# Two value passes for the 65 keys of a head group's last tile, their four parts stacked in the rows of the array

### What does this kernel compute?

```python
def _L0_xattn_ref(latents, context, Wq, Wk, Wv, Wo):
    ...
    hidden = jnp.concatenate([context, latents], axis=1)
    q = (latents @ Wq.T).reshape(b, q_len, H, HD)
    k = (hidden @ Wk.T).reshape(b, s_len, KV, HD)
    v = (hidden @ Wv.T).reshape(b, s_len, KV, HD)
    ...
    scores = jnp.einsum('bkgqd,bksd->bkgqs', q, k) * scale
    attn = jax.nn.softmax(scores.astype(jnp.float32), axis=-1).astype(q.dtype)
    out = jnp.einsum('bkgqs,bksd->bkgqd', attn, v)
    ...
    return out @ Wo.T
x = x + _L0_xattn_ref(_layernorm(x, axis=-1), ctx_4096, Wq, Wk, Wv, Wo)
x = x + _L0_ffn_ref(_layernorm(x, axis=-1), W_gate, b_gate, W_e, b_e)
```

### What was edited?

For the last tile of each head group, the value product is two matmuls per half in place of three. The first has, in the 128 rows of the array, the high values of keys 0 to 63 twice, against the remainders of their probabilities (rows 0 to 63) and their rounded probabilities (rows 64 to 127). The second has 97 rows: the low values of those keys against the rounded probabilities, and key 64 with its high value, its low value and its remainder in rows 64, 65 and 96. To lay this out, ScalarE writes a third exponential (64 rows, to partitions 64 to 127), and VectorE makes a second subtraction of one row. The last value tile of the projections is copied by four ScalarE operations in place of one and split by two subtractions in place of one. The odd last column of a chunk is written by one more small operation on ScalarE and one on VectorE. In the output stage, two semaphores of ScalarE are merged into one, not shown here.

```diff
+    PAIRED = P // 2
+    ONE_HI, ONE_LO = PAIRED + 1, 3 * P // 4
+    assert TILES[-1][1] == PAIRED + 1 and SE == S + 1 and CHUNKS[-1][1] % P == PAIRED + 1
...
+        def paired(b, g, whole):
+
+            return b * (KV + 1) + g // NTL + (2 if g == NG - 1 and whole else 1)
...
+                    pool.wait_ge(ones_set, 3)
+                    nc.gpsimd.memset(v_lo[PAIRED:ONE_LO, NTL - 1, :, :].bitcast(F32), 0.0).then_inc(ones_set, 1)
+                    pool.wait_ge(ones_set, 4)
+                    nc.gpsimd.memset(v_lo[ONE_LO:ONE_LO + 1, NTL - 1, :, HD:R].bitcast(F32), 1.0).then_inc(ones_set, 1)
+                    pool.wait_ge(ones_set, 5)
+                    nc.gpsimd.memset(v_lo[PAIRED:ONE_HI + 1, NTL - 1, :, HD:R].bitcast(F32), 1.0).then_inc(ones_set, 1)
+                    pool.wait_ge(ones_set, 6)
+                    nc.gpsimd.memset(v_lo[PAIRED:ONE_HI, NTL - 1, :, HD:R].bitcast(F32), 0.0).then_inc(ones_set, 1)
+                    pool.wait_ge(ones_set, 7)
...
-                w = even(CHUNKS[c][1])
+                w = CHUNKS[c][1]
 
                 for n, part in enumerate(h_parts(c)):
                     if c < 2:
 
                         act.wait_ge(pv_done, CREDIT + b * NG - (2 - n if c == 0 else 0))
+                    if w % 2:
+                        nc.scalar.activation(h_at(0, c)[:, part, w:w + 1], h_raw[:, c % 2, part, w - 1:w], ACT.Copy)
                     nc.scalar.activation(h_at(0, c)[:, part, 0:w], h_raw[:, c % 2, part, 0:w], ACT.Copy).then_inc(h_hi_done, 1)
...
+                    elif is_last(i):
+                        v_ps = pr_ps[n % NB][:, 0:KVD].rearrange("p (k d) -> p k d", k=KV)
+                        act.wait_ge(ones_set, 7)
+                        nc.scalar.activation(v_hi[0:PAIRED, i, :, 0:HD], v_ps[0:PAIRED], ACT.Copy)
+                        nc.scalar.activation(v_lo[PAIRED:ONE_HI + 1, i, :, 0:HD], v_ps[PAIRED:ONE_HI + 1], ACT.Copy)
+                        nc.scalar.activation(v_hi[PAIRED:P, i, :, 0:HD], v_ps[0:PAIRED], ACT.Copy)
+                        nc.scalar.activation(v_lo[ONE_LO:ONE_LO + 1, i, :, 0:HD], v_ps[PAIRED:ONE_HI], ACT.Copy).then_inc(pr_hi_done, 2)
                     else:
                         m = TILES[i][1]
                         nc.scalar.activation(v_hi[0:m, i, :, 0:HD], pr_ps[n % NB][0:m, 0:KVD].rearrange("p (k d) -> p k d", k=KV),
...
-                m = TILES[g % NTL][1]
+                t = g % NTL
+                m = ONE_HI + 1 if is_last(t) else P
...
                 s_in = s_ps[0:m, g % 2, :, :].rearrange("p a n -> p (a n)")
 
                 for cols, whole in column_parts(g):
+                    if is_last(t):
+                        nc.scalar.activation(p_at(1, g)[PAIRED:P, cols], s_in[0:PAIRED, cols], ACT.Exp, scale=SCALE).then_inc(paired_done, 1)
                     nc.scalar.activation(p_at(0, g)[0:m, cols], s_in[:, cols], ACT.Exp, scale=SCALE)
+                    if is_last(t):
+                        act.wait_ge(paired_done, paired(b, g, whole))
                     nc.scalar.activation(s_in[:, cols], s_in[:, cols], ACT.Exp, scale=SCALE).then_inc(
                         exp_done if whole else exp_half_done, 1)
...
-                w = even(CHUNKS[c][1])
+                w = CHUNKS[c][1]
                 for n, part in enumerate(h_parts(c)):
                     dve.wait_ge(h_hi_done, b * (NCH + 1) + (1 + n if c == 0 else c + 2))
+                    if w % 2:
+                        nc.vector.tensor_tensor(h_at(1, c)[:, part, w:w + 1], h_raw[:, c % 2, part, w - 1:w], h_at(0, c)[:, part, w - 1:w],
+                                                ALU.subtract)
                     nc.vector.tensor_tensor(h_at(1, c)[:, part, 0:w], h_raw[:, c % 2, part, 0:w], h_at(0, c)[:, part, 0:w],
                                             ALU.subtract).then_inc(h_split, 1)
...
             def split_p(b, g):
-                m = TILES[g % NTL][1]
-                full = s_ps[0:m, g % 2, :, :].rearrange("p a n -> p (a n)")
+                m = PAIRED if is_last(g % NTL) else P
+                full = s_ps[:, g % 2, :, :].rearrange("p a n -> p (a n)")
                 for cols, whole in column_parts(g):
                     if whole:
                         dve.wait_ge(exp_done, b * NG + g + 1)
                     else:
                         dve.wait_ge(exp_half_done, halves(b, g))
-                    nc.vector.tensor_tensor(p_at(1, g)[0:m, cols], full[:, cols], p_at(0, g)[0:m, cols],
+                    if is_last(g % NTL):
+                        nc.vector.tensor_tensor(p_at(0, g)[ONE_LO:ONE_LO + 1, cols], full[PAIRED:ONE_HI, cols],
+                                                p_at(0, g)[PAIRED:ONE_HI, cols], ALU.subtract)
+                    nc.vector.tensor_tensor(p_at(1, g)[0:m, cols], full[0:m, cols], p_at(0, g)[0:m, cols],
                                             ALU.subtract).then_inc(p_split if whole else p_half_split, 1)
...
-                    m = TILES[i][1]
+                    m = PAIRED if is_last(i) else P
                     dve.wait_ge(pr_hi_done, projected(b, n + 1))
+                    if is_last(i):
+                        nc.vector.tensor_tensor(v_lo[PAIRED:ONE_HI, i, :, 0:HD],
+                                                pr_ps[n % NB][PAIRED:ONE_HI, 0:KVD].rearrange("p (k d) -> p k d", k=KV),
+                                                v_lo[PAIRED:ONE_HI, i, :, 0:HD], ALU.subtract)
                     nc.vector.tensor_tensor(v_lo[0:m, i, :, 0:HD], pr_ps[n % NB][0:m, 0:KVD].rearrange("p (k d) -> p k d", k=KV),
                                             v_hi[0:m, i, :, 0:HD], ALU.subtract).then_inc(pr_split, 2)
...
                 kv, t = divmod(g, NTL)
                 s0, m = TILES[t]
+                m = even(m)
                 keys = slice(s0, s0 + m)
                 cols = slice(half * BANK, (half + 1) * BANK)
...
             def values(g, half):
                 kv, t = divmod(g, NTL)
-                m = TILES[t][1]
                 cols = slice(half * BANK, (half + 1) * BANK)
-                pairs = three_passes(v_hi[0:m, t, kv, :], v_lo[0:m, t, kv, :], p_at(0, g)[0:m, cols], p_at(1, g)[0:m, cols])
+                if is_last(t):
+                    pairs = ((v_hi[:, t, kv, :], p_at(1, g)[:, cols]),
+                             (v_lo[0:ONE_LO + 1, t, kv, :], p_at(0, g)[0:ONE_LO + 1, cols]))
+                else:
+                    pairs = three_passes(v_hi[:, t, kv, :], v_lo[:, t, kv, :], p_at(0, g)[:, cols], p_at(1, g)[:, cols])
                 for n, (stationary, moving) in enumerate(pairs):
                     last = nc.tensor.matmul(o_ps[0:R, half, :], stationary, moving,
-                                            start=(t == 0 and n == 0), stop=(t == NTL - 1 and n == 2))
+                                            start=(t == 0 and n == 0), stop=(is_last(t) and n == 1))
                 return last
```

More of the change, by code:

```diff
@@ L445, in attention @@
         exp_half_done = sem("a_exp_half_done")
+        paired_done = sem("a_paired_done")
         p_split = sem("a_p_split")
@@ L533, in even, with is_last @@
             return w + w % 2
+        def is_last(t):
+            return t == NTL - 1
         H_PARTS_AHEAD = sum(len(h_parts(c)) for c in range(H_AHEAD))
@@ L961, in project @@
                     else:
-                        m = TILES[i][1]
+                        m = even(TILES[i][1])
                         at = i % (CW // P) * P
@@ L1191, in output_and_routed_experts @@
         var_eps_done = sem("o_var_eps_done")
-        std_done = sem("o_std_done")
+        std_and_id_done = sem("o_std_and_id_done")
         rstd_done = sem("o_rstd_done")
@@ L1195, in output_and_routed_experts @@
         pads_set = sem("o_pads_set")
-        id_done = sem("o_id_done")
         x2_turned = sem("o_x2_turned")
@@ L1281, in place_rows @@
                 pool.wait_ge(xn_done, n + 1)
-                pool.wait_ge(id_done, n + 1)
+                pool.wait_ge(std_and_id_done, 2 * (n + 1))
                 pool.wait_ge(slots_done, n + 1)
@@ L1470, in _ @@
                 act.wait_ge(var_eps_done, i + 1)
-                nc.scalar.activation(std[:, i:i + 1], var_eps[:, i:i + 1], ACT.Sqrt).then_inc(std_done, 1)
+                nc.scalar.activation(std[:, i:i + 1], var_eps[:, i:i + 1], ACT.Sqrt).then_inc(std_and_id_done, 1)
                 if i == 0:
@@ L1476, in _ @@
                     act.wait_ge(rows_placed[i % RING], 32 * (i // RING))
-                nc.scalar.activation(xs[:, i % RING, D:D + 1], token_ids[:, i:i + 1], ACT.Copy).then_inc(id_done, 1)
+                nc.scalar.activation(xs[:, i % RING, D:D + 1], token_ids[:, i:i + 1], ACT.Copy).then_inc(std_and_id_done, 1)
                 for k in FIRST_HALVES[i]:
@@ L1560, in normalize @@
                     split_x(0)
-                dve.wait_ge(std_done, i + 1)
+                dve.wait_ge(std_and_id_done, 2 * i + 1)
```

### Where does the old version spend its time?

How to read it: one execution, slowest core, us unless ns; L and a number is a source line. 1 busy time by engine, 2 the same in 40 slices (tenths; PEclk the granted TensorE clock), 3 DMA queues, 4 the chain that set the end, 5 groups by cost and what they waited for, 6 DMA issues and landing times. The chain is left out here.

```text
span 1324.3 us, 15965 instructions
## 1 busy us (share of the span) xinstructions
PE 1275.9 (96%) x5952; PEld 1028.9 (78%) x5952; DVE 900.7 (68%) x1371; ACT 703.4 (53%) x884; POOL 190.0 (14%) x182
## 2 busy tenths in 40 slices
PE   7999999999999999999999999999999999998994
PEld 5889877777898777778987777789877777787773
DVE  6217787684577876845877877467778776876644
ACT  4334556657644566576345665753556658631431
POOL 4230001001110010012000100120001000112352
PEclk9999999999999999999999999999999999999997
DMA  6730001122430020224300200320101005775597
GB/s 224 240 118 21 12 1 59 44 90 59 162 100 13 1 83 20 90 71 151 98 13 1 94 1 25 84 80 24 61 1 36 1 24 159 246 232 189 173 302 261
DMA packets 72668, 121.25 MB, mean 92 GB/s; under 512 B 10479, under 2 KB 33007, under 8 KB 72592
## 3 DMA queue, kind: packets, MB, share of 16 engines
q1 hardware_dynamic: 60432, 83.65, 19.9%
q0 software_dynamic: 9008, 30.56, 6.9%
q10 hardware_dynamic: 3152, 6.03, 1.3%
HBM read 92.62 MB, written 48.49 MB: 107 GB/s over the span
## 5 line engine op out<-in xcount | busy, mean ns | idle before, releaser
L790 DVE TENSOR_TENSOR work<-banks,work 128x1024 fp32r<-128x1024 f32 (+3 forms) x248 | 294.7, 1188 | 169.2 <-ACT banks L724 160.5
L723 ACT ACTIVATE work<-banks 128x1024 fp32r<-128x1024 f32 (+3 forms) x248 | 247.4, 998 | 272.0 <-PE banks L911 272.0
L770 DVE TENSOR_REDUCE a_m_part<-banks 128x1 f32<-128x512 f32 (+1 forms) x512 | 311.8, 635 | 46.9 <-PE banks L885 42.8
L919 PE MATMUL banks<-work,values_hi 128*97 128x512 f32 (+1 forms) x960 | 301.9, 396 | 0.0
L724 ACT ACTIVATE banks<-banks 128x1024 f32<-128x1024 f32 (+3 forms) x248 | 245.9, 992 | 0.0
L885 PE MATMUL banks<-a_kt_hi,a_q_hi 96*128 96x512 f32 (+1 forms) x512 | 193.4, 384 | 5.5 <-DVE a_m_part L770 5.5
L919 PEld LDWEIGHTS banks<-work,values_hi 128*97 128x97 f32 (+1 forms) x960 | 154.3, 163 | 53.9 <-ACT group_result L733 2.3
L909 PE MATMUL banks<-a_q_hi,a_kt_hi 97*128 97x512 f32 (+1 forms) x480 | 190.8, 397 | 2.6 <-DVE work L790 2.6
L910 PE MATMUL banks<-a_q_lo,a_kt_hi 96*128 96x512 f32 (+1 forms) x480 | 190.3, 396 | 0.0
L911 PE MATMUL banks<-a_q_hi,a_kt_lo 96*128 96x512 f32 (+1 forms) x480 | 189.2, 394 | 0.0
L919 PE MATMUL banks<-work,values_lo 128*97 128x512 f32 (+1 forms) x480 | 189.0, 394 | 0.0
(11 more groups left out here) (190 smaller groups left out, 1472.9 us busy)
## 6 DMA issues: line engine op xcount, KB each, us to landing
slot_rows<-empty_slots SPq DMA_DIRECT2D x8, 2112.0 KB, 12.2
landing<-context_t POOLq DMA_DIRECT2D x14, 768.0 KB, 8.1
queries_t<-queries_leaving SPq DMA_DIRECT2D x24, 256.0 KB, 2.5
queries_landing<-queries_t POOLq DMA_DIRECT2D x16, 384.0 KB, 3.8
sums_spread<-softmax_sums SPq DMA_DIRECT2D x16, 384.0 KB, 3.1
attended_t<-group_result SPq DMA_DIRECT2D x16, 384.0 KB, 3.4
values_lo<-attended_t SPq DMA_DIRECT2D x8, 768.0 KB, 5.4
e_xg<-slot_rows SPq DMA_DIRECT2D x21, 264.0 KB, 4.1
```

Of the source, the lines that this page charges most:

```text
L723: nc.scalar.activation(p_at(0, g)[0:m, cols], s_in[:, cols], ACT.Exp, scale=SCALE)
L770: nc.vector.reduce_max(m_part[:, j, c:c + 1], m_ps[:, n % 2, 0:JOB_CHUNKS[c][1]], AX_X).then_inc(mm_reduced, 1)
L790: nc.vector.tensor_tensor(p_at(1, g)[0:m, cols], full[:, cols], p_at(0, g)[0:m, cols], ALU.subtract).then_inc(p_split if whole else p_half ...
L919: last = nc.tensor.matmul(o_ps[0:R, half, :], stationary, moving, start=(t == 0 and n == 0), stop=(t == NTL - 1 and n == 2))
```

### How fast was the old version?

| | before |
|---|---|
| median of 3 runs | 1323.37 us (1322.34 to 1326.06) |
| profiled execution: its time, its span | 1326.09 us, 1324.3 us |
| TensorE matmul busy | 1275.9 us, 96% |
| VectorE busy | 900.7 us, 68% |
| ScalarE busy | 703.4 us, 53% |
| GpSimd busy | 190.0 us, 14% |
| mean granted TensorE clock | 0.99 of full speed |

### What happened to the run time?

Slower: a run takes 2.1% more time than it did.

The changed kernel takes 1352.62 us (median, 1348.3 to 1353.34), the kernel before 1324.36 us on the same chip. The ratio is 1.0212, 95% interval 1.0191 to 1.0233: 28 us slower. The prediction said 1339.5 us, 1331 to 1347.

A forecast was written before the change was run, and what follows sets the result against it. TensorE was taken to bound the attention. 1323.4 us plus 10 (middle groups), 5.5 (batch ends) and 2 (value copies) made 1341, put at 1339.5 us for partly absorbed delays, range 1331 to 1347.

The forecast's parts named there:

- The loop is what TensorE will wait for: Middle groups: added ScalarE and VectorE work lengthens the loop handing probabilities back, which has 0.8 us to spare, so TensorE stops.
- One row costs as much as 64: Last tile's second subtraction on VectorE: its single row should cost by its columns, about 1.15 us in a queue.
- TensorE stops for 1.3 us: Loop of each middle group: third exponential (0.92 us) and second subtraction (about 1.15), together 2.07 us against 0.8 of slack.
- and saves 0.47, a loss of 0.8 us in each of the 12 groups: Groups followed by another of their batch: 1.3 us stop less 0.47 us for the matmuls removed, 10 us in all.
- The batch ends, 5.5 us: Extra half exponentials and half subtractions before the next chunk's split: 1.5 us for three batches, 1 us last, saving counted.
- TensorE already waited for this split: Batch ends: VectorE splits the next batch's first chunk only after the added halves, and TensorE already waits for that chunk.
- The value copies, 2 us: Each batch's last value tile: four ScalarE copies and two subtractions delay TensorE about 0.5 us, four times.
- small delays are often partly absorbed: Whole kernel: reason given for putting the likeliest time at 1339.5 us, below the sum of 1341 us.

### Why was the prediction right in its direction and 13 us short?

Forecast were 1339.5 us (1331 to 1347); the changed kernel took 1352.62, the kernel before 1324.36. The main cause of the 28 us: the split of each head group's last tile comes 2.29 us later, by a third exponential on ScalarE (1.05 us from its start to the next) and a one-row subtraction on VectorE (1.24 us). The scores two tiles later wait for it on TensorE, and the loop had only 0.79 us to spare, so they come 1.50 us late, twelve times; the four batch ends, where the same operations stand, add 6.7 us. The twelve groups lose 17.6 us in all. With both operations taken out, and everything else of the change left in, the kernel took 1321.87 us, a ratio of 0.9997 to the kernel before (0.9981 to 1.0013). Point by point:

- **The loop is what TensorE will wait for: right.** TensorE waits 18.3 us in all for the subtraction where it had waited 2.6; 16.2 of them are the twelve stops, 1.35 us each. With the subtraction of one row out the kernel took 1331.87 us, with the third exponential out 1333.61, against 1352.62 with both. They cost more together than apart, which is how a slack behaves that is used up once.
- **One row costs as much as 64: right, a little low.** The subtraction of 1x1024 took 1.22 us, and so does that of 64x1024:

```profile
L828 DVE TENSOR_TENSOR work<-banks,work 1x1024 fp32r<-1x1024 f32 x12 | 14.7, 1223 | 32.5 <-ACT banks L758 32.5
L830 DVE TENSOR_TENSOR work<-banks,work 64x1024 fp32r<-64x1024 f32 x12 | 14.6, 1217 | 0.2
```

  The Trainium skill's page "VectorE: DVE Perf Modes" (section "Why tensor_reduce can't reduce along partition axis") says that the engine streams along the free dimension, each partition a lane of its own; by that rule rows are no cost and columns are, and the trace agrees (1.22 us for 1024 columns, 0.69 us for 512, with 1 row as with 64).
- **"TensorE stops for 1.3 us": the scores come 1.50 us late.** The terms were each sized a little low: 0.92 us for the exponential measured 1.05, and 1.15 us for the subtraction 1.24. Over twelve groups that is 2.4 us.
- **"and saves 0.47, a loss of 0.8 us in each of the 12 groups": this step failed.** Two passes fewer were counted as 0.47 us saved in each group, and no wait behind them was looked for. They are followed by the next group's first values, which wait for ScalarE to copy the old group's result out of the same banks, and that copy comes behind the exponentials of tile 1, whose scores were issued before the saved passes. So tile 2 starts 0.47 us early and tile 3 on time. With the passes left out of the kernel before, and nothing added, the time was 1321.69 us against 1323.09, ratio 1.0001 (0.9981 to 1.0021); with that copy left out as well it was 1317.39 us, ratio 0.9959 (0.9944 to 0.9974). And with three passes put back into the changed kernel it took 1351.36 us, a ratio of 1.0220 beside 1.0212 with two. Between last tile and tile 4 the twelve groups lost 17.6 us, not 10. Of the 7.6 us more, 5.6 are the saving that wasn't there at tile 3, less 1.7 that come back between tile 3 and tile 4 of eight groups; some 2.4 are the longer stop, and about 1.1 a further 0.1 us by which tile 3 comes late in each group, which is not traced.
- **The batch ends, 5.5 us: mis-sized low.** Three of them cost 1.76 us each up to the next projection, and the last 1.45 us, 6.7 us in all. At the three ends with projections behind them hardly anything of the passes was left: they end in the wait for the second half's subtraction (1.02 us of TensorE standing still) and in the wait for the next chunk's split (7.33 us from the last scores to the projections with two passes, and with three). At the last end the third pass costs 0.2 us. That TensorE already waited for this split before the change was not so: its weight load did, for 0.21 us, but its matmuls followed each other unbroken (345.70, 345.93).
- **The value copies, 2 us: right.** The four small copies and two subtractions of a batch's last value tile, in place of one each, cost 0.57 us in each of four batches, 2.3 us.
- **Not counted at all: the granted clock, and not shown to matter.** In the changed kernel TensorE stood nearly still from 619 to 620 us and from 889 to 890 us (0.02 us busy), and at 621.4 and 891.0 us the granted clock fell to 0.50, the 1.2 GHz level, for 3.4 us each; from the first to the twelfth projection matmul it was then 3.27 and 3.57 us in place of 1.95 and 1.93. The first batch's end, with the same stops, had no such fall. But the kernel before had a fall too, at 895.2 us, behind a stop of 1.93 us that ended at 894.34, in the fourth batch's projections, and the projections of the last three batches took 211.4 us in all after the change against 210.8. Ahead of the kernel's tail 17.1 us were spent at the lower level, in place of 10.2. The page "TensorE: Matmul & The Clock Gate" of the Trainium skill ("Terms") prices such stretches at the time spent in them times the missing share of the clock; by that rule the 6.9 us more would cost 3.4 us, an estimate. The traces don't bear out so much: the sum below leaves 1.1 us for the clock and all else. And the changed kernel with three passes, with 10.2 us at the lower level like the kernel before, is as slow as the changed kernel (1351.36 us). That the stops brought the falls about is likely and not shown.
- **"small delays are often partly absorbed", 1.5 us taken off the sum: not borne out in the middle groups.** There nothing but the saving was absorbed. The sum itself said 1341; with 7.6 us more for the groups, 1.2 for the batch ends and 0.3 for the value copies it comes to 1350, and 1 us more for the kernel before, which took 1324.4 us beside the changed one and not 1323.4. The three terms as measured (17.6, 6.7, 2.3) make 26.6 us, where the last matmuls of the two profiles lie 27.7 apart. The 1.1 us between are a net of small differences, the largest of them 1.4 us more in the output stage, which the added operations don't touch and in which the clock fell once (at 1181 us).

### What carries over to other kernels?

In this kernel 32 passes taken off the bounding engine gave no gain that the timing could resolve (ratio 1.0001, 0.9981 to 1.0021). A removed pass is worth its time only if the next thing behind it doesn't wait for another engine; look for the next wait behind the removed work, and ask whether what ends it moved as well. For work added to another engine, measure the loop that hands data back (from the scores' end to the wait that consumes the split, here 0.79 us to spare), price each new operation by its columns, not its rows, and subtract the slack once. Where the sum of the added operations is well past the slack, the rest repeats in every group, as nothing later in TensorE's unbroken queue gives it back.

### What did the runs show of the hardware that had not been expected?

An exponential that signals a semaphore and writes to partitions 64 to 127 was followed by the next operation after 1.05 us (302.92 to 303.97), where its neighbours, reading and writing in the same partitions without a signal, were followed after 0.92 us (303.97 to 304.89). The halves show the same, 0.61 against 0.50 us. The signal is not the reason: the exponential at 304.89 signals too, in the same partitions, and was followed after 0.94 us (305.83). The half exponentials that come just ahead of one that writes to other partitions were followed late as well, after 0.61 us in place of 0.52. So the shift of partitions is the likely reason; it was not tried alone.

Copies of 1x384, 2x384 and 64x384 elements on ScalarE all took 0.48 to 0.49 us, as that of 65x384 had, and on VectorE the subtractions of 1x384 and 64x384 took 0.55 us each. To lay out a single odd row costs as much as a whole tile, on ScalarE and on VectorE.
